# One merged event list for all engines, two copies of the stacked Q and K, and row maxima taken with an added mask row

### What is the reference?

```python
def _L0_attn_ref(x):                      # cosine-similarity attention
    norms = jnp.linalg.norm(x, axis=-1)
    sim = einsum('bil,bjl->bij', x, x) / maximum(norms_i * norms_j, 1e-08)
    return softmax(sim) @ x + x

def _L0_ffn_ref(x, ...):                  # 16 heads of 8, latent 64, 4 experts of 512
    q = rope(heads(rmsnorm(x, norm1_w) @ Wq.T))
    latent = layernorm(rmsnorm(x, norm1_w) @ Wdkv.T, ln_g, ln_b)
    k, v = rope(heads(latent @ Wuk.T)), heads(latent @ Wuv.T)
    scores = where(causal, q @ k.T / sqrt(8), -inf)
    x = x + (softmax(scores) @ v) @ Wo.T
    y = rmsnorm(x, norm2_w)
    top = argmax(y @ gate_w.T + gate_b)   # one expert of four per token
    return x + relu(y @ W1[top].T + b1[top]) @ W2[top].T + b2[top]

x = x + 0.5 * _L0_ffn_ref(_layernorm(x), ...)
x = x + _L0_attn_ref(_layernorm(x))
x = x + 0.5 * _L0_ffn_ref(_layernorm(x), ...)
```

### Which lines change?

The table of stages is replaced by six streams of events (front, maxima, scores, products of the sums, chain to the experts, experts), and one long string says how they are merged, one unit at a time. All engines and the transfer queue walk that list. The stacked Q and K have two copies by parity of the item. A unit of maxima holds whole causal rows of a query tile, and VectorE adds a mask row and takes the maximum in one instruction per head and tile, where a matmul added the mask and a reduction took block maxima. The sums and the expert result have an accumulator each, read by ScalarE; the result is transposed through the small banks. ScalarE takes over the casts of Q and K, and GpSimd the residual base.

```diff
-MAX_UNITS = tuple((kind, at, half) for half in range(2) for kind, at in
-                  (*(("diag", qt) for qt in range(NT)),
-                   *(("odd", NHALF * half + p) for p in range(NHALF)),
-                   *(("two", NHALF * half + p) for p in range(0, NHALF, 2))))
+                  (*((kind, NHALF * half + p) for p in range(NHALF) for kind in ("02", "3")),
+                   *(("1", NHALF * half + p) for p in range(0, NHALF, 2))))
+MAX_TILES = {"02": ((0, 0, 0), (2, 0, 128)), "3": ((3, 0, 0),), "1": ((1, 0, 0), (1, 1, 256))}
...
+MID = ("mid_moments", "mid_norm", "mid_square", "T_U", "rnorm", "RROW", "pairs", "DOTS0", "DOTS1", ("esim", 0), "DOTS2",
+       ("esim", 1), "DOTS3", ("esim", 2), ("esim", 3), "AV0", "AV1")
+FRONT = ("moments", "norm", "T_N", "LATENT", "zn", "Q", "QR", "split_q", "T_Z", "K", "KR", "split_k")
+CHAIN = ("T_O", "WO", "norm2", "T_N2", "LOGIT", "split_x", "T_OH", "MASK0", "MASK1", "MASK2", "MASK3")
...
+STREAMS = "fmspce"
+MERGE = """
+ff0ffffffffffffffmmffmsmmfmmmmmfmffmmmmmmmmmmfmf1sssssssmmpsmsspmmspsmsmsmmpspmssmpssmmssmsmsmmpsmpm
+mmpppmpfccssffssfcsssffsscfsscffpccpssffsspscfpseeseecsseesfspceemspemmeeemmppmmeecsspemmpmmeeemmemp
...
 def schedule():
+    rest = {name: iter([e for item in range(N_ITEM) for e in events_of(name, item)]) for name in STREAMS}
+    setup = {"0": ("setup", 0, 0), "1": ("setup", 1, 0)}
+    out = [setup[x] if x in setup else next(rest[x]) for x in "".join(MERGE.split())]
...
-        qs = sb("qs", [P, NPAIR, T], BF16)
-        ks = sb("ks", [P, NPAIR, T], BF16)
+        qs = [sb(f"qs{i}", [P, NPAIR, T], BF16) for i in range(2)]
+        ks = [sb(f"ks{i}", [P, NPAIR, T], BF16) for i in range(2)]
...
+            def base(item):
+                now = x[item % B]
+                pool.tensor_scalar(o[:, :, :], x2[:, :, :], 0.5, None, ALU.mult).then_inc(pool_step.sem, 1)
+                pool.wait_ge(*pool_step.at(item, 1))
+                pool.tensor_tensor(now[:, :, :], now[:, :, :], o[:, :, :], ALU.add).then_inc(base_ready.sem, 1)
...
+            def cast(item, s, part):
...
+                nc.scalar.activation(parts[:, s, part, :], (rope_a, rope_b)[part][:, :], ACT.Copy)\
+                    .then_inc(cast_done[s].sem, 1)
...
-                    for j in range(2):
-                        last = pe.matmul(SC[i][:, j, :], ident_b[:, :],
-                                         mask_q[:, :].unsqueeze(1).to_broadcast([P, NHALF, P]), start=False, stop=True)
...
+                for qt, step, to in MAX_TILES[kind]:
+                    cols, p = (qt + 1) * P, at + step
                     for j in range(2):
-                        last = block_row(j, 3 * P, at, 1, 1, False, True)
+                        last = pe.matmul(SC[i][:, j, to:to + cols], qs[item % 2][head(j), p, qt * P:cols], ks[item % 2][head(j), p, 0:cols],
+                                         start=True, stop=True)
...
-                V_.tensor_reduce(to, blocks, AX.X, ALU.max).then_inc(sc_free[i].sem, 1)
+                for qt, step, to in MAX_TILES[kind]:
+                    cols, p = (qt + 1) * P, at + step
+                    for j in range(2):
+                        spare = 2 * to + j * cols
+                        ins = V_.tensor_tensor_reduce(junk[:, i, spare:spare + cols], SC[i][:, j, to:to + cols], mask_q[:, T - cols:T],
+                                                      1.0, -3e38, ALU.add, ALU.max,
+                                                      row_max[:, qt, 2 * p + j:2 * p + j + 1])
+                ins.then_inc(sc_free[i].sem, 1)
...
-                V_.tensor_copy(oT_raw[:, g, :], A[a][:, :]).then_inc(a_free[a].sem, 1)
```

More of the change, by code:

```diff
@@ L71, in at @@
         return self.sem, item * self.per + n
[L77 to L94, removed]
@@ L116 @@
 UNIT_COLS = ((0, 512), (512, 1024), (1024, PCOLS))
-MAX_PER_CHUNK = 2
-def schedule():
[L122 to L188, removed]
@@ new lines, with events_of @@
+MID = ("mid_moments", "mid_norm", "mid_square", "T_U", "rnorm", "RROW", "pairs", "DOTS0", "DOTS1", ("esim", 0), "DOTS2",
+       ("esim", 1), "DOTS3", ("esim", 2), ("esim", 3), "AV0", "AV1")
+FRONT = ("moments", "norm", "T_N", "LATENT", "zn", "Q", "QR", "split_q", "T_Z", "K", "KR", "split_k")
+CHAIN = ("T_O", "WO", "norm2", "T_N2", "LOGIT", "split_x", "T_OH", "MASK0", "MASK1", "MASK2", "MASK3")
+def events_of(stream, item):
+    if stream == "f":
+        names = (MID if item >= B else ()) + FRONT
+    elif stream == "m":
+        names = (*(("max", m) for m in range(N_MAX)), "nmax", "T_NMAX")
+    elif stream == "s":
+        names = ("V", *(("score", unit) for unit in range(N_SCORE)))
+    elif stream == "p":
+        names = [x for g in range(NG) for x in (("sum", g), ("out", g), f"T_OUT{g}")]
+    elif stream == "c":
+        names = CHAIN
+    else:
+        names = ["HIDDEN0"]
+        for c in range(1, NCH):
+            names += [f"HIDDEN{c}", ("second", c - 1)]
+        names += [("second", NCH - 1), "turn_y", "T_Y"]
+    return [(*x, item) if isinstance(x, tuple) else ("work", x, item) if x[0].isupper() else (x, 0, item) for x in names]
@@ L189, in schedule @@
+"""
+def schedule():
+    rest = {name: iter([e for item in range(N_ITEM) for e in events_of(name, item)]) for name in STREAMS}
+    setup = {"0": ("setup", 0, 0), "1": ("setup", 1, 0)}
+    out = [setup[x] if x in setup else next(rest[x]) for x in "".join(MERGE.split())]
+    assert not any(list(events) for events in rest.values())
     return out
 SCHEDULE = schedule()
[L195 to L203, removed]
@@ L206, in by_turns @@
-def by_turns(kinds):
[L207 to L218, removed]
+def by_turns(kinds):
+    taken = [event for event in SCHEDULE if event[0] in kinds]
+    return {event: (i % 2, i // 2 + 1) for i, event in enumerate(taken)}
@@ L221, in program @@
+WORK_AT = by_turns(("work",))
+SCORE_AT = by_turns(("score", "max"))
 def program(nc, x_in, out, w):
@@ L353, in program @@
         stack_stored = [signal(f"{s}_stack_stored", 16 * len(SLOTS)) for s in "qk"]
-        stack_loaded = [signal(f"stack_loaded{i}", 16 * 4) for i in range(2)]
+        stack_loaded = [[signal(f"{s}_stack_loaded{i}", 16 * 2) for i in range(2)] for s in "qk"]
         nmax_ready = signal("nmax_ready", 1)
@@ L361, in program @@
         w_free = [signal(f"w_free{i}") for i in range(2)]
-        a_full = [signal(f"a_full{i}") for i in range(2)]
-        a_free = [signal(f"a_free{i}") for i in range(2)]
+        sum_full = signal("sum_full", NG)
+        sum_free = signal("sum_free", NG)
+        y_full = signal("y_full")
+        y_free = signal("y_free")
+        base_ready = signal("base_ready")
+        pool_step = signal("pool_step")
+        qk_ready = [signal(f"{s}_ready") for s in "qk"]
+        rest_ready = [signal(f"{s}_rest_ready") for s in "qk"]
+        cast_done = [signal(f"{s}_cast_done", 2) for s in "qk"]
         n2_ready = signal("n2_ready", 1)
@@ L394, in last_of @@
             return sorted(at.items())
-        def accum(item, what, k=0):
-            return ACCUM_AT[what, k, item]
         @block.sync
@@ L420, in _, with store_stack @@
                 load_x(item)
-            def store_stacks(item):
-                for s, stack in enumerate((q_stack_d, k_stack_d)):
-                    sp.wait_ge(*parts_ready[s].at(item, 1))
-                    for first, n, part in SLOTS:
-                        src = parts[:, 1, 0:n, :] if s else parts[:, 0, part:part + 1, :].to_broadcast([P, n, T])
-                        sp.dma_start(stack[first:first + n].rearrange("s m n -> m s n"), src)\
-                          .then_inc(stack_stored[s].sem, 16)
-                    if s == 0:
-                        load_q(item, 0)
+            def store_stack(item, s):
+                stack = (q_stack_d, k_stack_d)[s]
+                sp.wait_ge(*parts_ready[s].at(item, 1))
+                if item:
+                    for half in range(2):
+                        sp.wait_ge(*stack_loaded[s][half].at(item, 0))
+                for first, n, part in SLOTS:
+                    src = parts[:, 1, 0:n, :] if s else parts[:, 0, part:part + 1, :].to_broadcast([P, n, T])
+                    sp.dma_start(stack[first:first + n].rearrange("s m n -> m s n"), src)\
+                      .then_inc(stack_stored[s].sem, 16)
@@ L433, in rows_of, with load_stack @@
             def rows_of(stack, j, half):
                 return stack.rearrange("s (d j p) n -> j (s d) p n", d=HD, j=2)[j, :, NHALF * half:NHALF * (half + 1)]
-            def load_q(item, half):
-                if item:
-                    for i, k in last_of(item - 1, "score", range(N_SCORE // 2 * half, N_SCORE // 2 * (half + 1))):
+            def load_stack(item, s, half):
+                if item >= 2:
+                    for i, k in last_of(item - 2, "score", range(N_SCORE // 2 * half, N_SCORE // 2 * (half + 1))):
@@ L440, in load_q @@
                         sp.wait_ge(*sc_full[i].at(0, k))
-                if half == 0:
```

(154 more changed lines are left out.)

138 lines of the change are left out of this document (56 added, 82 removed).

### What did one profiled run look like?

The page is one execution under the profiler, slowest core; times in us unless marked ns, Lnnn a source line. Parts: engine busy times, 40 slices in busy tenths (PEclk is TensorE's granted clock), DMA queues, the critical chain, the costliest instruction groups (busy, mean ns, idle before and its releaser), DMA issues.

```text
span 881.0 us, 11233 instructions
## 1 busy us (share of the span) xinstructions
PE 696.4 (79%) x4290; PEld 351.9 (40%) x4290; DVE 500.9 (57%) x1127; ACT 293.5 (33%) x402; POOL 151.0 (17%) x312
## 2 busy tenths in 40 slices
PE   4754775678977896788968789677896788977997
PEld 2512222334542444434444344443444434442554
DVE  4784548555756484564844648456484574832240
ACT  1002420352334323343233422334223343246432
POOL 3001310330023101230012310123101230014000
PEclk9765796599968998878986799887998879979999
DMA  6600320042003200023000140101500014000000
GB/s 202 167 1 5 99 70 3 2 120 48 4 27 102 67 1 29 1 87 81 1 29 1 43 125 1 30 1 36 132 1 17 1 58 111 1 16 1 1 13 13
DMA packets 29740, 38.45 MB, mean 44 GB/s; under 512 B 3412, under 2 KB 25048, under 8 KB 29400
## 3 DMA queue, kind: packets, MB, share of 16 engines
q1 hardware_dynamic: 29688, 37.74, 15.5%
HBM read 22.66 MB, written 15.60 MB: 43 GB/s over the span
## 4 chain that ended last, share of the span: by engine, by line
PE 57%; DVE 24%; ACT 8%; POOL 7%; issue 2%; DMA 1%; SPq 1%; DVEq 0%; ACTq 0%
DVE block_max L1010 9%; PE accum L831 9%; PE accum L846 9%; PE work L651 6%; ACT pT L572 6%; PE work L668 4%; PE score L800 4%; POOL pT L530 4%; PE work L646 3%; POOL powout L520 3%; PE work L659 3%; PE score L820 3%; PE work L661 2%; PE work L706 2%; PE work L660 2%; PE score L797 2%
## 5 line engine op out<-in xcount | busy, mean ns | idle before, releaser
L572 ACT ACTIVATE pT<-score 128x1024 f32<-128x1024 f32 (+1 forms) x192 | 159.9, 882 | 172.2 <-PE score L820 171.3
L1010 DVE TENSOR_REDUCE block_max<-score 128x8 f32<-128x1024 f32 x160 | 186.7, 1218 | 35.3 <-PE score L789 18.5
L530 POOL TENSOR_SCALAR_AFFINE_SELECT pT<-pT 128x256 f32<-128x256 f32 x256 | 109.2, 447 | 322.7 <-ACT pT L572 322.6
L621 ACT ACTIVATE hid<-work,b 128x512 f32<-128x512 f32 x128 | 88.0, 687 | 196.5 <-PE work L661 195.7
L846 PE MATMUL accum<-hid,w 128*128 128x512 f32 x256 | 133.4, 605 | 0.0
L831 PE MATMUL accum<-pT,v 128*32 128x512 f32 (+3 forms) x1024 | 92.0, 508 | 24.7 <-POOL pT L530 24.6
L820 PE MATMUL score<-qs,ks 64*128 64x512 bf16 (+3 forms) x512 | 72.6, 348 | 27.1 <-ACT pT L572 15.7
L520 POOL TENSOR_TENSOR powout<-powin,half_pow 128x4 f32<-128x4 f32 (+1 forms) x24 | 29.2, 1218 | 338.9 <-DVE powin L1107 177.7
L659 PE MATMUL work<-xe,w 128*128 128x512 f32 x128 | 74.0, 578 | 2.5 <-ACT v L557 2.4
L1029 DVE COPY oT_raw<-accum 128x512 f32<-128x512 f32 x32 | 22.0, 688 | 75.9 <-PE accum L831 75.9
L831 PEld LDWEIGHTS accum<-pT,v 128*32 128x32 f32 x1024 | 32.6, 124 | 76.0 <-issue 45.9
(11 more groups left out here) (150 smaller groups left out, 799.5 us busy)
## 6 DMA issues: line engine op xcount, KB each, us to landing
qs<-q_stack_d SPq DMA_DIRECT2D x32, 256.0 KB, 4.2
ks<-k_stack_d SPq DMA_DIRECT2D x32, 256.0 KB, 4.6
q_stack_d<-parts SPq DMA_DIRECT2D x8, 384.0 KB, 2.6
k_stack_d<-parts SPq DMA_DIRECT2D x8, 384.0 KB, 3.5
q_stack_d<-parts SPq DMA_DIRECT2D x8, 256.0 KB, 2.9
k_stack_d<-parts SPq DMA_DIRECT2D x8, 256.0 KB, 3.6
x_item<-in_x SPq DMA_DIRECT2D x4, 256.0 KB, 6.8
w<-in_W2T SPq DMA_DIRECT2D x1, 1024.0 KB
```

Source lines behind the costliest of these rows:

```text
L530: ins = pool.affine_select(out=tile, in_=tile, compare_op=ALU.is_ge, fill=0.0, base=0, pattern=[[0, 2], [1, P]], channel_multiplier=-1)
L572: nc.scalar.activation(pT[:, g % 2, half:half + 2, first:last], SC[i][:, :, 0:last - first], ACT.Exp, scale=SCALE).then_inc(sc_free[i].sem, 1)
L621: nc.scalar.activation(hid[:, c % 4, :], W[i][:, :], ACT.Relu, bias=b1[:, c:c + 1])\
L1010: V_.tensor_reduce(to, blocks, AX.X, ALU.max).then_inc(sc_free[i].sem, 1)
```

### What were the times without the change?

| | before |
|---|---|
| median of 3 runs | 891.62 us (880.44 to 900.64) |
| profiled execution | 882.8 us, span 881.0 us |
| granted TensorE clock, mean | 0.854 |
| TensorE busy | 696.4 us (79%) |
| VectorE busy | 500.9 us (57%) |
| ScalarE busy | 293.5 us (33%) |
| GpSimd busy | 151.0 us (17%) |

### What did the forecast say?

TensorE was taken to set the end: 892 - 31 matmul time + 10 start - 50 idle time + 20 score banks = 841 us, less a few us for shorter start gaps: 836 us, range 790 to 890.

### Faster or slower?

Faster: a run takes 22.1% less time than it did.

| | before | after |
|---|---|---|
| median | 887.14 us (4 runs, 880.44 to 900.64) | 688.61 us (4 runs, 686.81 to 693.72) |
| ratio, 95% interval | 1 | 0.7791 (0.7708 to 0.7874) |
| profiled span | 881.0 us | 684.8 us |
| TensorE busy, rest of the span | 696.4, 184.6 us | 592.8, 92.0 us |
| granted TensorE clock | 0.854 | 0.935 |

The ratio is that of the fast runs, which leave out the 900.64 us.

A forecast was written before the change was run, and what follows sets the result against it.

The forecast's parts named there:

- matmul time saved: TensorE: mask matmuls, row and diagonal products, about 105 us, become 512 matmuls of about 74 us: -31 us.
- a slower start: Start of the kernel: item 0's maxima are paced by VectorE, adding about 10 us.
- half of the idle time: TensorE from 165 to 765 us: two copies and one merged list remove half of about 100 us idle: -50 us.
- slower maxima: Two score banks are held longer, at about 1.8 us a unit instead of 1.2: +20 us.
- a few us less: Start of the kernel: shorter gaps bring the sum from 841 to 836 us.
- the clock had no term: TensorE from 165 to 765 us: granted clock of 0.84 to 0.93 named, but no gain from it in the sum.
- What bounds the kernel: Whole kernel: TensorE sets the end, busy 696.4 of 881.0 us; VectorE near 550 us stays below TensorE's 665.
- VectorE would work 100 us more on the maxima: VectorE: 160 reductions of 186.7 us become 512 fused instructions of about 0.57 us each, 290 us: +100 us.
- The work moved off VectorE would relieve it by 50 us: VectorE: casts, copies of sums and smaller ones leave for ScalarE and GpSimd, about -50 us of its work.

### Why was the prediction wrong?

The main cause of the measured outcome is the merged order. With everything in the change but the order, the kernel took 894.67 us; with the order as well 688.61 us, by the same 3,778 matmuls. TensorE's idle time fell from 219.1 to 92.0 us (-127) and its busy time from 673.4 to 592.8 us (-81), while its mean granted clock rose from 0.841 to 0.935. With a single copy of Q and K the merged order still gave 745.29 us: of the 206 us, 149 belong to the list and 57 to the second copy, which lets the loads of Q and K come early.

The forecast, 836 us, was the sum 892 - 31 (matmul time saved) + 10 (a slower start) - 50 (half of the idle time) + 20 (slower maxima), and a few us less. It was 147 us too high. Two steps failed: the clock had no term, and the idle time was taken at half. Point by point:

- **What bounds the kernel: right.** TensorE sets the end before and after; it is busy 79% of the span before and 87% after.
- **The maxima would take 31 us from TensorE: right, but not as a gain of their own.** With only the maxima changed in the old kernel, TensorE was 25.8 us less busy and the time 884.44 us against 882.45 us: its waits for VectorE's maxima grew to 48.3 us. In the merged order the new maxima did bring 23 us (711.70 against 688.61 us).
- **VectorE would work 100 us more on the maxima: mis-sized, it was 22 us.** With only the maxima changed, VectorE's busy time went from 500.9 to 523.3 us. The forecast added 287 ns and 81 ns from rows and scaled with the columns; the trace has the next instruction 0.47 us after one of 384 columns and 0.61 us after one of 512, with the read of the accumulator beside it. By these spacings a unit of maxima takes about 1.3 us, not 1.8 us, where it took 1.2 us before.
- **Slower maxima would cost 20 us at the score banks and 10 us in the start: right in the old order, not owed in the merged one.** With only the maxima changed, TensorE's waits for VectorE's maxima grew by 25.8 us, from 22.5 to 48.3. After the change they are 17.9 us. The first score product does start later, at 94.3 us instead of 80.9 us, but other work stands beside it: by 165 us, 96 of the 512 score matmuls have started, where it was 72, and TensorE's idle time in the start is 64.7 us, 66.3 us before.
- **The work moved off VectorE would relieve it by 50 us: right and worthless alone.** With the old order, VectorE went from 523.3 to 475.9 us while the kernel took 894.67 us; TensorE waited 36.0 us for ScalarE's exponentials instead of 15.7 us.
- **Half of the idle time in the middle would go, 50 us: the first step that failed, by about 41 us.** There was no reason in the rows for a half. From 165 to 565 us, TensorE's busy share rose from about 84 to 95 of 100; behind 165 us its idle time fell by 91 us, from 118.2 to 27.4. The four largest waits of the middle stretches were each for a short chain of another engine's work, the longest single ones 1.8 to 3.5 us; a list that keeps other items' matmuls at hand covers nearly all of them at once.
- **The clock had no term at all: the step that failed most, by about 74 to 78 us.** The rows showed 0.84 to 0.93 in the middle stretches, and the text named this and left it out of the sum. In this kernel a gap costs twice: itself, and the slower matmuls behind it. With 392 useless matmuls put into the old kernel's waits, the clock rose from 0.854 to 0.927, the other matmuls took 49 to 59 us less, and the time stayed at 884.71 us against 882.45 us. The Trainium skill, "TensorE: Matmul & The Clock Gate", section "HAM oscillation — how this bites in real kernels", describes a kernel whose waits throttle the array again and again, and advises to reorder the loop so that it stays warm. This case's runs agree: filling the waits raised the clock, and the reordering raised it to between 0.98 and 1.00 in the middle of the span, with useful work.

The account of the 196.2 us between the two profiled spans is thus: 92.6 us of idle time, and 103.6 us of busy time. Of the busy time, 25.8 to 29.9 us are the maxima (measured in the old and in the merged order). The rest, about 74 to 78 us, goes with the clock. Before, TensorE was at work for 197.7 us while the lower of the clock's two levels (1.2 and 2.4 GHz) was granted, after the change for 60.4 us. In both kernels the widest matmul of the weighted sums took 1,060 ns wholly at the lower level and 605 ns wholly at the upper; 58 of the 256 ran wholly at the lower and 38 partly before, 24 and none after. The second of the three matmuls of an expert's hidden layer, at the upper level in both kernels but for one, took 392 and 395 ns. That the clock makes up all of the rest is argued, not measured: matmul records overlap and their ends are modelled, and one group of Q's products, 860 ns before and 622 ns after, had 618 ns in the old order too, at a clock of 0.841. The split is good to some us only.

Against the forecast, the clock is 74 to 78 us, the other half of the idle time 41 us, the 30 us for slower maxima and a slower start were not owed, and the sum began at 892 us, where the profiled run of the kernel before took 882.8 us. Together these are about 155 us; the sum, before its last few us, was 152 us too high.

What stays open: which of the six streams gains most from being mixed with which was not tried, and the 16 maxima that had to move with the single copy may hold a few of the 57 us. The merged order was never run without the separate accumulators or with the casts left on VectorE. They brought nothing in the old order; whether the merged list needs them is not shown.

### What carries over to other kernels?

Where the engine that sets the end waits for many short chains of other engines, let every engine walk one list in which several items are mixed unit by unit, with operands double-buffered so that their loads come early; here, cheaper matmuls for the maxima were worth nothing before that was done (884.44 against 882.45 us) and 23 us after it. Size such a change by the idle time of the whole stretch, of which three quarters went here behind the start, plus what the matmuls take longer at the lowered clock, not by a half of the waits. Read the cost of a short VectorE instruction from the distance to the next one's start, not from its duration.

### What did the runs show of the hardware?

- Filling waits with 101.0 us of useless matmuls raised the mean granted clock from 0.854 to 0.927, shortened the others by 49 to 59 us and left the time as it was (ratio 1.0026): 39.6 us of the added work went into idle time, and the clock gave back nearly all of the rest.
- The clock falls after much shorter waits than 3 us too. In the kernel before, from 124 to 131.5 us, TensorE's longest wait was 0.74 us, in front of each of several units of maxima; the granted clock was then 0.50, the lower level, from 131.5 to 138 us.
- VectorE's accumulator read of 83 ns starts with the next instruction and adds nothing to its queue, and consecutive fused instructions overlap by about 0.08 us: VectorE's groups of the maxima rose by about 70 us (186.7 to 213.2 + 43.0), its total by 22.4 us.
